# Seven more split down-projections, and six subtractions moved to GpSimd

**Profile.** One profiled execution on the slowest core, in us unless ns is written; L12 is line 12 of the kernel. 1 busy time (PEld: TensorE's weight loads), 2 busy tenths in 40 slices (PEclk: granted clock), 3 DMA queues, 4 the chain that ended last, 5 costly groups with the idle time before them and its releaser, 6 DMA issues.

```text
span 245.8 us, 2701 instructions
## 1 busy us (share of the span) xinstructions
PE 236.7 (96%) x898; PEld 156.0 (63%) x898; DVE 201.9 (82%) x298; ACT 152.8 (62%) x189; POOL 15.5 (6%) x40
## 2 busy tenths in 40 slices
PE   7989799998999999999999999999999999999985
PEld 2434266765675668886755768877577688656643
DVE  1698889879999696999998959987899579859373
ACT  2768559999743558896517568855745597355421
POOL 7700000003000020000000200000001000000000
PEclk9999999999999999999999999999999999999999
DMA  6950033415172465000533491001425620054121
GB/s 169 430 216 0 1 132 104 156 42 112 24 256 85 150 111 211 0 1 0 184 117 134 128 239 59 3 1 71 191 88 184 201 85 0 7 169 125 46 85 43
DMA packets 9740, 26.79 MB, mean 109 GB/s; under 512 B 1408, under 2 KB 2432, under 8 KB 9600
## 3 DMA queue, kind: packets, MB, share of 16 engines
q1 hardware_dynamic: 8832, 24.26, 28.4%
q0 software_dynamic: 608, 2.10, 4.9%
q10 hardware_dynamic: 288, 0.27, 0.3%
HBM read 22.31 MB, written 2.23 MB: 100 GB/s over the span
## 4 chain that ended last, share of the span: by engine, by line
PE 83%; DVE 9%; ACT 5%; issue 2%; DVEq 0%; ACTq 0%
PE pair L899 33%; PE acc L905 14%; PE acc L899 13%; PE pair L905 10%; PE pair L998 5%; PE pair L927 3%; PE pair L1023 1%; PE acc L1032 1%; DVE act L726 1%; DVE h_lo L737 1%; PE pair L1114 1%; ACT L521 1%; ACT L519 1%; ACT L501 1%; DVE g_rows L620 1%
## 5 line engine op out<-in xcount | busy, mean ns | idle before, releaser
L456 ACT ACTIVATE act<-pair 128x1024 f32<-128x1024 f32 (+1 forms) x56 | 49.3, 880 | 56.6 <-PE pair L899 55.4
L899 PE MATMUL pair<-xs_hi,w_hi 128*128 128x512 f32 x112 | 47.2, 491 | 0.7 <-DVE w_lo L658 0.5
L726 DVE TENSOR_TENSOR act<-act,g_rows 128x1024 f32<-128x1024 f32 (+1 forms) x30 | 30.2, 1007 | 17.4 <-ACT act L456 16.1
L905 PE MATMUL acc<-act,wd_sb 128*128 128x512 f32 x90 | 43.3, 592 | 0.0
L899 PE MATMUL pair<-xs_hi,w_lo 128*128 128x512 f32 x112 | 36.1, 392 | 0.0
L899 PE MATMUL pair<-xs_lo,w_hi 128*128 128x512 f32 x112 | 36.0, 391 | 0.0
L737 DVE TENSOR_TENSOR h_lo<-act,h_hi 128x1024 fp32r<-128x1024 f32 (+1 forms) x29 | 31.6, 1089 | 0.0
L899 PEld LDWEIGHTS pair<-xs_hi,w_hi 128*128 128x128 f32 x112 | 20.5, 189 | 16.1 <-issue 11.6
L469 ACT CAST h_hi<-act 128x1024 fp32r<-128x1024 f32 (+1 forms) x29 | 27.2, 937 | 0.5 <-DVE act L726 0.5
L905 PEld LDWEIGHTS acc<-act,wd_sb 128*128 128x128 f32 x90 | 17.0, 189 | 13.6 <-issue 11.8
L899 PEld LDWEIGHTS pair<-xs_hi,w_lo 128*128 128x128 f32 x112 | 21.0, 188 | 6.0 <-issue 1.7
(11 more groups left out here) (173 smaller groups left out, 341.6 us busy)
## 6 DMA issues: line engine op xcount, KB each, us to landing
g_rows<-gates_dram SPq DMA_DIRECT2D x18, 512.0 KB, 4.6
g_rows<-gates_dram SPq DMA_DIRECT2D x12, 256.0 KB, 3.2
w_sb<-gates_dram SPq DMA_DIRECT2D x6, 512.0 KB, 3.6
X<-xT SPq DMA_DIRECT2D x3, 512.0 KB, 5.2
outT<-X SPq DMA_DIRECT2D x3, 512.0 KB, 2.7
w_sb<-w SPq DMA_DIRECT2D x1, 1088.0 KB, 9.2
post<-w SPq DMA_DIRECT2D x2, 512.0 KB, 5.9
w_sb<-gates_dram SPq DMA_DIRECT2D x4, 256.0 KB, 3.3
```

Source lines behind the costliest of these rows:

```text
L456: nc.scalar.activation(act[:, k % 4, 0:n], ps[:, 0:n], ACT.Silu if k < NS else ACT.Gelu).then_inc(read, 1)
L726: nc.vector.tensor_tensor(h, h, gate_rows[(t * NE + e) % ROWS][:, 0:n], ALU.mult).then_inc(gated, 1)
L899: mm = nc.tensor.matmul(ps[:, c], w, x[:, c], start=first and w is w_hi and x is x_hi, stop=last and x is x_lo)
L905: mm = nc.tensor.matmul(ps[:, c], w, x[:, c], start=first, stop=last)
```

**Starting point.**

| what | value |
|---|---|
| median of 3 runs | 247.97 us (247.91 to 248.61) |
| profiled execution, its own time | 247.88 us |
| span of its profile | 245.8 us |
| TensorE matmul busy | 236.7 us, 96% |
| VectorE busy | 201.9 us, 82% |
| ScalarE busy | 152.8 us, 62% |
| GpSimd busy | 15.5 us, 6% |
| chain that ended last | PE 83%, DVE 9%, ACT 5%, issue 2% |
| granted TensorE clock | 9 tenths or more in all 40 slices |

**Computes.**

```python
for e in range(N_SHARED):                       # 2 shared experts, as 4 chunks of 128 hidden units
    h = silu(x @ s_w1[e].T) * (x @ s_w3[e].T)
    shared_out = shared_out + h @ s_w2[e].T
gates_full = ...                                # top 2 of 8 by sigmoid scores
for e in range(N_EXPERTS):                      # 8 routed experts, a chunk of 128 hidden units each
    h = gelu(x @ r_w1[e].T)
    routed_out = routed_out + h @ r_w2[e].T * gates_full[:, e:e + 1]
out = (shared_out / 2 + routed_out) / 4
```

**Patch.** Every tile but the first has chunks 2 to 10 split: three more in the second tile, two more in the third, none in the fourth, two more in the last. GpSimd makes the low parts of chunks 2 to 5 of the second tile and of 2 and 4 of the third; VectorE makes the others. GpSimd's own work for the next tile is put in order with these: the seeds at k = 1, the accumulating DMA after k = 5. The first split chunk of all is now chunk 2 of the second tile, and a semaphore of its own counts GpSimd's low parts.

```diff
-SPLITS = ((), (5, 6, 7, 8, 9, 10), (4, 5, 6, 7, 8, 9, 10),
-          (2, 3, 4, 5, 6, 7, 8, 9, 10), (4, 5, 6, 7, 8, 9, 10))
+SPLITS = ((), (2, 3, 4, 5, 6, 7, 8, 9, 10), (2, 3, 4, 5, 6, 7, 8, 9, 10), (2, 3, 4, 5, 6, 7, 8, 9, 10), (2, 3, 4, 5, 6, 7, 8, 9, 10))
+BY_POOL = ((), (2, 3, 4, 5), (2, 4), (), ())
...
+        def wait_low(eng, t, k):
+            by_pool = k in BY_POOL[t]
+            eng.wait_ge(hid_lo_pool if by_pool else hid_lo, count_low(t, k, by_pool))
...
+            def split_hidden(t, k):
+                n = TILES[t][1]
+                c = split_count(t, k)
+                i = (c - 1) % LAG
+                pool.wait_ge(hid_hi, c)
+                nc.gpsimd.tensor_tensor(h_lo[:, i, 0:n], act[:, k % 4, 0:n], h_hi[:, i, 0:n].bitcast(F32),
+                                        ALU.subtract).then_inc(hid_lo_pool, 1)
...
             for t in range(1, NT):
-                if t + 1 < NT:
-                    pool.wait_ge(init_scan, t + 1)
-                    seed(t + 1)
-                    add_hidden(t + 1)
+                for k in range(NK):
+                    if t + 1 < NT and k == 1:
+                        pool.wait_ge(init_scan, t + 1)
+                        seed(t + 1)
+                    if k in BY_POOL[t]:
+                        split_hidden(t, k)
+                    if t + 1 < NT and k == 5:
+                        add_hidden(t + 1)
...
                 if old[0] >= 1 and old[1] in SPLITS[old[0]]:
-                    a.wait_ge(hid_lo, split_count(*old))
+                    wait_low(a, *old)
...
-                    if k - 1 in SPLITS[t]:
+                    if k - 1 in SPLITS[t] and k - 1 not in BY_POOL[t]:
                         split_hidden(t, k - 1)
...
-                                       before_lo=lambda: pe.wait_ge(hid_lo, split_count(t, k)))
+                                       before_lo=lambda: wait_low(pe, t, k))
```

More of the change, by code:

```diff
@@ L236, in build @@
         chunk_done = sem("chunk_done")
-        hid_hi, hid_lo = sem("hid_hi"), sem("hid_lo")
+        hid_hi, hid_lo, hid_lo_pool = sem("hid_hi"), sem("hid_lo"), sem("hid_lo_pool")
         h_added = sem("h_added")
@@ L290, in split_count, with count_low @@
             return SPLIT_LIST.index((t, k)) + 1
+        def count_low(t, k, by_pool):
+            return sum((j in BY_POOL[s]) == by_pool for s, j in SPLIT_LIST[0:split_count(t, k)])
+        def wait_low(eng, t, k):
+            by_pool = k in BY_POOL[t]
+            eng.wait_ge(hid_lo_pool if by_pool else hid_lo, count_low(t, k, by_pool))
         def wait_x1(eng, t):
```

**Forecast.** TensorE was taken to bound the kernel from about 65 us to the end; 247.97 - 2.0 (split products) + 0.5 (stalls) = 246.5 us, between 245.8 and 248.3. Chances: faster by over 0.3% 0.64, within 0.3% 0.23, slower 0.13.

**Effect.** Change in run time: +1.9%.

The changed kernel takes 252.65 us (median of 6 runs, 250.92 to 253.38) against 247.79 us (6 runs, 247.63 to 248.61): 1.0188 times as long, with a 95% interval of 1.0163 to 1.0212. It is slower by 4.9 us, where 246.5 us was forecast. The profiled execution took 251.17 us and has a span of 249.1 us, 3.3 us more than before. Runs of one kernel fall into groups about 1.2 us apart (the kernel before, in the 38 runs of the experiments: 247.1 to 248.1 and 248.4 to 249.1 us), so medians of small sets can differ by that much with no change.

The account below looks back on a forecast made before the run.

Parts of the forecast that it names:

- Seven split chunks take 2.0 us off TensorE: Second, third and last tiles' down-projections: five 1024-wide save 0.34 us each, two 512-wide 0.17 each, 2.0 us off the path.
- GpSimd's subtractions take 1.4 to 3 us and are hidden: Six 1024-column subtractions, estimated from a 512-column select of 0.72 us; a chunk every 3.1 us, wanted some 9 us after its fill.
- An allowance of 0.5 us for stalls: Added to the forecast time for a late DMA, if GpSimd's reads slow VectorE or the fourth subtraction ends late.
- The accumulating DMA is the tight place: GpSimd's queue, next tile's DMA: issued at 87.55 us, 1.2 us of slack, nearly all eaten by the second tile's 1.0 us gain.
- The way to a slower kernel: GpSimd and VectorE hinder each other over memory, subtractions take 4 us or more, DMA 2 to 3 us late: 249 us; slower 0.13.
- The rival, that GpSimd is simply slow and late: Rival in the memset experiments: GpSimd's late low parts and DMA cost the time, 250 us or more; no chance given.
- The other rival: Rival in the all-on-VectorE experiment: extra casts and split chunks delay ScalarE and TensorE, 251 us or more; no chance given.

**Why the prediction was wrong.**

The main cause of the measured slowdown is mutual exclusion between GpSimd and VectorE at SBUF reads. While one of GpSimd's subtractions runs, a VectorE instruction with two SBUF operands does nothing until it ends, and the other way round. In the changed kernel that stretches VectorE's work by 9.3 us (211.5 us busy against 202.2 for the same instructions with two memsets in place of each subtraction, its value left out), and 5.3 us reach the end: span 249.1 us with the six subtractions, 243.8 us with two memsets for each. With the 2.0 us gained by the split products that makes the 3.3 us between the profiled runs. The other 1.5 us of the measured 4.9 go with a lower clock and are not traced (see the clock below). Starts on TensorE (the last line on ScalarE), us from the start of each kernel's own span:

| | before | changed | with two memsets for each subtraction |
|---|---|---|---|
| rank product in the second tile | 82.89 | 83.47 | 82.27 |
| logits for the third tile | 94.28 | 95.48 | 93.27 |
| transpose of the gates, third tile | 115.61 | 117.94 | 114.58 |
| rank product in the third tile | 134.14 | 137.50 | 132.35 |
| last copy | 243.26 | 246.59 | 241.25 |

Against the memsets the changed kernel is 1.2 us behind at the first of these, and then falls back by 1.0, 1.2, 1.8 and 0.2 us. TensorE's two waits for VectorE, 1.34 and 1.61 us, stand before the two rank products; the DMA that came late stands before the logits.

Point by point:

- **Seven split chunks take 2.0 us off TensorE.** Right. With the subtractions replaced by memsets the span is 2.0 us shorter than before (243.8 against 245.8 us) and the time 0.9924 of before (0.9891 to 0.9957).
- **GpSimd's subtractions take 1.4 to 3 us and are hidden.** Mis-sized, and the wrong question. They took 3.2 us on average, up to 4.37, because they wait for VectorE; 2.2 us is what one takes once it runs. The 3.1 us between two chunks, by which they were called hidden, rests on no row; the second tile's low parts began 4.5, 4.0 and 2.7 us apart with memsets in their place. The page "GPSIMD Engine Reference" of the Trainium skill, section 3.1, has 4497 ns for an fp32 `tensor_tensor` add of 2048 columns; half of that is an estimate of 2.25 us, and the trace agrees (2.18 and 2.19 us from the end of the scan that held it off). TensorE waited for such a low part only once, 0.46 us. What counted was what the subtraction did to others.
- **An allowance of 0.5 us for stalls.** This is the term that failed: it measured 5.3 us between the profiled runs. The prediction named the condition ("unless GpSimd's reads slow VectorE") and priced it as a small chance. In the trace four of VectorE's products are stretched by 1.0 to 2.2 us in the second tile and two by 1.0 and 2.1 us in the third. The page "SBUF — State Buffer" of the Trainium skill, section "SBUF: two separate sides", says that the pair of ports which the two engines share is an exclusive lock, which whoever starts first gets for the whole instruction. Its section "Who interferes with whom" says that a VectorE instruction with two SBUF inputs contends with a GpSimd instruction that reads SBUF, not with one that only writes. The runs agree with each part: memsets stretch nothing (1.22 us beside one); copies with one operand do (2.0 us); subtractions of 256 columns hold VectorE for 0.5 us where those of 1024 held it for 2.2; a VectorE product with an operand in PSUM keeps its 1.20 us.
- **The accumulating DMA is the tight place.** Right, but not the only one. It went out 2.4 us later (89.93 against 87.55 us). Of this 0.8 us is the scan, which was forecast to come a subtraction earlier and came later instead, since VectorE was behind; the rest is the fourth subtraction, stretched to 4.37 us, ahead of the DMA in GpSimd's queue. The 1.2 us of slack behind the DMA were gone: ScalarE's rounding and the logits began at 95.46 and 95.48 us. Giving that one subtraction back to VectorE did not bring it back (252.42 us, 1.0141 of before): the DMA came 0.4 us earlier only, once the later start of that profiled run (1.2 us, before the second tile) is taken off, as the low part then stood ahead of the scan.
- **A wait that was not looked for.** In the second and the third tile the rank product, a matmul on X, waits for the residual that VectorE adds to X just before it, which is held off by a subtraction: 1.34 and 1.61 us of idle TensorE. Before, it had no wait there.
- **The way to a slower kernel** that was named, at 249 us, had the mechanism right, and the DMA did go out 2.4 us late. But subtractions of 4 us or more were not needed (3.2 us on average), and its time was 3.65 us too low. A slower kernel was given a chance of 0.13.
- **The clock.** It was left out. The six runs of the changed kernel took 250.92 and 251.17 us at a mean granted clock of 1.0 and 0.999, and 252.49 to 253.38 us at 0.980 to 0.993. So 1.5 us of the 4.9 lie between the profiled run and the median, and go with a lower clock. Three of the six are at 0.980 to 0.986; none of the 38 runs of the kernel before that ran beside the experiments is below 0.992. Where it falls in the changed kernel was not traced. In other kernels it was seen in several places: with all low parts on VectorE from about 96.7 to 100.1 us, after 0.55 us of idle TensorE and 2 us of 8-column matmuls; with each subtraction in four pieces from 92 to 95 us, after TensorE had waited 2.80 us for a low part; and with only the fifth chunk's low part on VectorE from about 11.2 to 14.5 us, at the start of the kernel, which the change does not touch (with two copies it was 0.50 from 12 to 14 us as well). That the 1.5 us come from the change is likely by the counts, but not shown.

The rival, that GpSimd is simply slow and late, is worth about 1.5 us, the smaller part. With four memsets for each subtraction GpSimd is busy 4.0 us per low part, longer than with a subtraction, and the kernel takes 0.9984 of before (0.9959 to 1.0009), where two memsets gave 0.9924 (0.9891 to 0.9957); with two copies, 3.5 us of GpSimd that also read, it takes 2.15 us more in the same set of runs. The other rival, that the added casts and split chunks do the harm, falls with the memsets too, which keep them all. But moving the subtractions to VectorE is no way out: 1.0048 of before (1.0021 to 1.0075). VectorE's scan and the DMA behind it came 0.8 us later than before, and in the profiled run the clock was half for 3.4 us after it, which cost about 1.7 us.

**What to carry to other kernels.**

An idle GpSimd is not free capacity for elementwise work when the busy VectorE works on two SBUF operands: count each subtraction of 1024 columns there as up to 2.2 us that VectorE may lose, and look for what waits on VectorE behind it. Memsets on GpSimd cost VectorE nothing here (202.2 us busy against 201.9 before), though four of them kept a DMA waiting in GpSimd's own queue. A VectorE product with an operand in PSUM ran beside a GpSimd read in its usual 1.20 us. In a timeline, compare the ends: an instruction that ends about its own plain duration after the other engine's end (1.08 us here, for products of 1.22) was locked out, and its length is waiting.

**What the runs showed of the hardware that was not expected.**

- One SBUF operand read by GpSimd is enough: VectorE's products beside a copy took 1.99 and 2.06 us instead of 1.22. That is less than beside a subtraction (2.23 and 3.42 us), as a copy is shorter (1.04 us).
- Cutting GpSimd's work small helps VectorE and hurts GpSimd: a low part in four pieces took 5.6 us against 3.2 in one, and the kernel 1.0186 of before, no better than with one piece.
- GpSimd can be held off for long. With all low parts on VectorE, GpSimd's copy of 32 columns for the seeds began at 88.89 us and took 5.26 us, to 94.15; VectorE ran one two-operand product after another in SBUF until 94.06. In the third tile it was the same: 5.24 us, from 142.16 to 147.40, with VectorE's products ending at 147.33. In the kernel before, the same copies took 0.72 and 1.23 us. The first of those (88.09 to 88.81 us) also began in a row of such products on VectorE (87.49 to 90.99 us) and yet got in after one of them, so what decides who goes next is not shown.

```profile
88.89 5.26 POOL L370 COPY seeds<-condT_sb 128x32 f32<-128x32 f32 x1
...
92.84 1.22 DVE L763 TENSOR_TENSOR x_lo<-X,x_hi 128x1024 fp32r<-128x1024 f32 x1
```
